# Two and three extra picked tiles by turns in the last layer of a graph network

## The diff under test

In the last layer an odd iteration has three extra picked tiles of quad 1 and an even one two, so GpSimd gathers one tile of that quad in odd iterations and two in even ones. The third tile goes to the second picking bank, and its mask is a second VectorE multiply. The loops of TensorE, VectorE and GpSimd over the last layer walk pairs of iterations, with the first and the last two outside the loop. The row of extra codes, its buffer and the one-hots are 384 elements wide instead of 256; VectorE compares 128 of them in layers 0 to 3 (384 in the closing iteration of layers 1 to 3) and 384 in the last layer, where it compared 256 in all five.

```diff
-XT = 2
+XE = 2
+XT = 3
+PAIRS = (NIT - 2) // 2
 CW = 2 * QE + XT * P
...
-def extra(layer, it):
+def extra(layer, it, odd):
     if first_layer(layer):
         return 0 if opening(it) else XF
-    return XT if layer is LAST else 1
+    if layer is LAST:
+        return XT if odd else XE
+    return 1
+
+def widest(layer, it):
+    if first_layer(layer):
+        return XF
+    return XT if layer is LAST or closing(it) else 1
...
+def peeled_pairs(engine, body):
+    for u in range(U):
+        body(0, u, 0, 0)
+    with engine.Fori(0, PAIRS, 1) as pair:
+        for odd in (1, 0):
+            for u in range(U):
+                body(pair * 2 + (2 - odd), u, pair, odd)
+    for it in range(2 * PAIRS + 1, NIT):
+        for u in range(U):
+            body(it, u, (it - 1) // 2, it % 2)
...
-                        for k in range(extra(layer, it) if u == XQ else 0, QT):
+                        for k in range(extra(layer, it, odd) if u == XQ else 0, QT):
                             pool.indirect_dma_start(
...
-                    for t in range(extra(layer, it)):
+                    for t in range(extra(layer, it, odd)):
                         for j in range(JG):
                             for c in range(PIECES):
                                 last = nc.tensor.matmul(
-                                    pz[0][:, t * ZW:(t + 1) * ZW], pickx[:, j, t * P:(t + 1) * P],
+                                    pz[t // 2][:, t % 2 * ZW:(t % 2 + 1) * ZW], pickx[:, j, t * P:(t + 1) * P],
...
-                        last = nc.vector.tensor_scalar(pickx[:, j, :], codex[:, :], jbase[:, j:j + 1], None, ALU.is_equal)
+                        last = nc.vector.tensor_scalar(pickx[:, j, 0:w * P], codex[:, 0:w * P], jbase[:, j:j + 1], None, ALU.is_equal)
...
-                    nc.vector.tensor_tensor(
-                        zm[:, 0:nx, :, :], pz[0][:, 0:nx * ZW].rearrange("p (t b f) -> p t b f", t=nx, f=F),
-                        hotbx[:, 0:nx, :].unsqueeze(3).to_broadcast([P, nx, BG, F]), ALU.mult).then_inc(s_zmx, 1)
+                    for c in range(0, nx, 2):
+                        k = min(2, nx - c)
+                        last = nc.vector.tensor_tensor(
+                            zm[:, c:c + k, :, :], pz[c // 2][:, 0:k * ZW].rearrange("p (t b f) -> p t b f", t=k, f=F),
+                            hotbx[:, c:c + k, :].unsqueeze(3).to_broadcast([P, k, BG, F]), ALU.mult)
+                    last.then_inc(s_zmx, 1)
...
-                peeled_ends(pe, last)
+                peeled_pairs(pe, last)
...
-                peeled_ends(dve, last)
+                peeled_pairs(dve, last)
```

More of the change, by code:

```diff
@@ L97, in closing, with rows_landed @@
     return isinstance(it, int) and it == NIT - 1
-def extra(layer, it):
+def extra(layer, it, odd):
     if first_layer(layer):
         return 0 if opening(it) else XF
-    return XT if layer is LAST else 1
-def rows_landed(layer, it, u):
+    if layer is LAST:
[5 more added lines that the diff above has]
+    return XT if layer is LAST or closing(it) else 1
+def rows_landed(layer, it, u, pair, odd):
     if u != XQ:
@@ L114, in rows_landed @@
     if layer is LAST:
-        return (first + (DEPTH - 1) * NIT * (QT - 1) + (it + 1) * (QT - XT)) * 16
+        first += (DEPTH - 1) * NIT * (QT - 1) + QT - XE
+        if opening(it):
+            return first * 16
+        first += QT - XT if odd else 2 * QT - XT - XE
+        return pair * ((2 * QT - XT - XE) * 16) + first * 16
     return ((layer - 1) * NIT + it + 1) * (16 * (QT - 1)) + first * 16
@@ L730, in layer_gathers, with gathers @@
                     pool.nop(nofuse=True)
-                    def gathers(it, u):
+                    def gathers(it, u, odd):
                         if u % HQ == 0:
@@ L743, in layer_gathers @@
                     for u in pooled(layer):
-                        gathers(0, u)
-                    with pool.Fori(1, NIT, 1) as it:
+                        gathers(0, u, 0)
+                    if layer is not LAST:
+                        with pool.Fori(1, NIT, 1) as it:
+                            for u in pooled(layer):
+                                gathers(it, u, 0)
+                        return
+                    with pool.Fori(0, PAIRS, 1) as pair:
+                        for odd in (1, 0):
+                            for u in pooled(layer):
+                                gathers(pair * 2 + (2 - odd), u, odd)
+                    for it in range(2 * PAIRS + 1, NIT):
                         for u in pooled(layer):
-                            gathers(it, u)
+                            gathers(it, u, it % 2)
                 layer_gathers(0)
@@ L1173, in pick_tile, with pick_extra @@
                     last.then_inc(s_z[k], 1)
-                def pick_extra(layer, it):
+                def pick_extra(layer, it, odd):
                     pe.wait_ge(s_pickx, layer * NIT + it)
@@ L1183, in pick_extra, with pick_next_extra @@
                                 last = nc.tensor.matmul(
-                                    pz[0][:, t * ZW:(t + 1) * ZW], pickx[:, j, t * P:(t + 1) * P],
+                                    pz[t // 2][:, t % 2 * ZW:(t % 2 + 1) * ZW], pickx[:, j, t * P:(t + 1) * P],
                                     pieces[:, j, c, :], start=j == 0 and c == 0, stop=j == JG - 1 and c == PIECES - 1)
                     last.then_inc(s_zx, 1)
-                def pick_next_extra(layer, it, u):
+                def pick_next_extra(layer, it, u, odd):
                     if u == U - 2 and not closing(it):
-                        pick_extra(layer, it + 1)
+                        pick_extra(layer, it + 1, 1 - odd)
                 def pick_rows(layer, it, u):
@@ L1201, in pick_ahead @@
                     pe.wait_ge(s_pieces, layer + 1)
-                    pick_extra(layer, 0)
+                    pick_extra(layer, 0, 0)
                     for t in range(QT):
@@ L1224, in first @@
                     half_steps(0, it, u, KD, w3p, True)
-                    pick_next_extra(0, it, u)
+                    pick_next_extra(0, it, u, 0)
                 peeled_ends(pe, first)
@@ L1241, in middle @@
                         half_steps(layer, it, u, KD, w3p, True)
-                        pick_next_extra(layer, it, u)
+                        pick_next_extra(layer, it, u, 0)
                     peeled_ends(pe, middle)
@@ L1247, in fast, with last @@
                 pick_ahead(LAST)
-                def last(it, u):
+                def last(it, u, pair, odd):
                     pick_rows(LAST, it, u)
@@ L1254, in last @@
                     half_steps(LAST, it, u, A8, wmp, False)
-                    pick_next_extra(LAST, it, u)
-                peeled_ends(pe, last)
+                    pick_next_extra(LAST, it, u, odd)
+                peeled_pairs(pe, last)
                 flush(LAST, A8, wmp, False)
@@ L1533, in bias2, with spread @@
                                             b2t[:, :].unsqueeze(1).to_broadcast([P, QT, KD]), ALU.add).then_inc(s_z2, 1)
-                def spread(layer, it, u):
+                def spread(layer, it, u, pair, odd):
                     g = layer * NQ + it * U + u
@@ L1545, in spread @@
                     else:
-                        dve.wait_ge(s_xj[u], rows_landed(layer, it, u))
+                        dve.wait_ge(s_xj[u], rows_landed(layer, it, u, pair, odd))
                         if u == XQ and not (first_layer(layer) and opening(it)):
@@ L1625, in reduce_picked, with compare_extra, reduce_extra @@
                                             axis=AX.X, op=ALU.add).then_inc(s_xr[k], 1)
-                def compare_extra(n):
+                def compare_extra(n, w):
                     dve.wait_ge(s_codex, (n + 1) * 16)
                     for j in range(JG):
-                        last = nc.vector.tensor_scalar(pickx[:, j, :], codex[:, :], jbase[:, j:j + 1], None, ALU.is_equal)
+                        last = nc.vector.tensor_scalar(pickx[:, j, 0:w * P], codex[:, 0:w * P], jbase[:, j:j + 1], None, ALU.is_equal)
                     last.then_inc(s_pickx, 1)
-                def reduce_extra(layer, it):
+                def reduce_extra(layer, it, odd):
                     n = layer * NIT + it - 1
-                    nx = extra(layer, it)
+                    nx = extra(layer, it, odd)
                     nc.vector.tensor_tensor(
@@ L1649, in reduce_extra, with picked @@
                                             axis=AX.X, op=ALU.add).then_inc(s_xrx, 1)
-                def picked(layer, it, u):
+                def picked(layer, it, u, odd):
                     if u == 3:
-                        compare_extra(layer * NIT + it)
+                        compare_extra(layer * NIT + it, widest(layer, it))
                     elif u == 7 and not closing(it):
-                        reduce_extra(layer, it + 1)
+                        reduce_extra(layer, it + 1, 1 - odd)
```

(20 more changed lines are left out.)

## The program it belongs to

```python
edge_index = jnp.stack([src, dst])
h = jnp.maximum(_layernorm(x, axis=-1), 0.0)
x = x + _L0_gnn_ref(h, edge_attr_6, ...)        # four layers
h = jnp.maximum(_layernorm(x, axis=-1), 0.0)
x = x + _L1_gnn_ref(h, edge_index, edge_attr_8, weight_matrix, bias, 12500)

def _L1_gnn_ref(x, edge_index, edge_attr, weight_matrix, bias, num_nodes):
    src = edge_index[0]
    dst = edge_index[1]
    x_j = x[src]
    msg = jnp.einsum('ea,aoi,ei->eo', edge_attr, weight_matrix, x_j)
    aggr = jax.ops.segment_sum(msg, dst, num_segments=num_nodes)
    return jax.nn.relu(aggr + bias)
```

## Where the time went without the edit

| what | value |
|---|---|
| median of 3 runs | 15225.7 us (15223.92 to 15229.69) |
| the profiled execution's own time | 15216.96 us |
| its span | 15215.2 us |
| TensorE busy | 14656.3 us, 96% |
| VectorE busy | 9958.1 us, 65% |
| GpSimd busy | 11289.6 us, 74% |
| mean granted TensorE clock | 0.992 |

### One profiled run, no edit

How to read it: one execution, slowest core, us unless ns; L and a number is a source line. 1 busy time by engine, 2 the same in 40 slices (tenths; PEclk the granted TensorE clock), 3 DMA queues, 4 the chain that set the end, 5 groups by cost and what they waited for, 6 DMA issues and landing times.

```text
span 15215.2 us, 501450 instructions
## 1 busy us (share of the span) xinstructions
PE 14656.3 (96%) x173278; PEld 13816.6 (91%) x173278; DVE 9958.1 (65%) x29605; ACT 3668.8 (24%) x11159; POOL 11289.6 (74%) x11947
## 2 busy tenths in 40 slices
PE   7999999999999999999999999999999989999998
PEld 6888888888999999999999999999999988888887
DVE  6555665556666666666666666666666666666666
ACT  3444444442111111111111111111111123333332
POOL 6777777776777777767777776777777767777777
PEclk9999999999999999999999999999999999999999
DMA  4443444444444444444444444444444431111121
GB/s 115 104 103 102 104 105 103 103 104 100 92 91 92 92 92 92 91 95 92 91 93 91 92 92 95 92 92 92 92 92 92 91 65 25 24 24 24 24 25 30
DMA packets 1502549, 1260.60 MB, mean 83 GB/s; under 512 B 656842, under 2 KB 1070529, under 8 KB 1502109
## 3 DMA queue, kind: packets, MB, share of 16 engines
q1 hardware_dynamic: 1119538, 1159.83, 26.9%
q0 software_dynamic: 381856, 98.43, 10.9%
q10 hardware_dynamic: 1072, 1.25, 0.0%
HBM read 979.53 MB, written 278.73 MB: 83 GB/s over the span
## 4 chain that ended last, share of the span: by engine, by line
PE 77%; POOL 11%; issue 7%; DVE 3%; DMA 1%; DVEq 0%; POOLq 0%; ACT 0%; SPq 0%; ACTq 0%
PE pz L1170 22%; PE pm L1084 18%; PE ph L1170 17%; POOL xj L738 11%; PE pz L1183 7%; PE ph L1062 4%; PE phalf L1106 3%; PE phalf L1072 3%; PE phalf L1103 1%; PE ph L1056 1%; DMA xj<-table,idxh 1%; PE phalf L1113 1%; DVE xb L1552 1%; PE phalf L1118 1%; DVE zm L1618 0%
## 5 line engine op out<-in xcount | busy, mean ns | idle before, releaser
L738 POOL DMA_INDIRECT xj<-table,idxh x11919 | 11279.6, 946 | 3897.8 <-issue 3462.7
L1170 PE MATMUL pz<-pieces,pick 128*128 128x224 bf16 x42420 | 4404.0, 259 | 0.0
L1170 PEld LDWEIGHTS pz<-pieces,pick 128*128 128x128 bf16 x42420 | 3992.3, 99 | 167.4 <-issue 108.7
L1084 PE MATMUL pm<-xb,h2e 128*128 128x96 f32 x25856 | 3466.4, 277 | 177.3 <-DVE xb L1552 177.3
L1170 PE MATMUL ph<-pieces,pick 128*128 128x224 bf16 x33936 | 3531.5, 260 | 0.0
L1084 PEld LDWEIGHTS pm<-xb,h2e 128*128 128x128 f32 x25856 | 3153.0, 192 | 260.8 <-DVE xb L1552 238.1
L870 ACT COPY mom<-pm 128x384 f32<-128x384 f32 x3232 | 1543.1, 477 | 7616.8 <-PE pm L1084 7614.3
L1170 PEld LDWEIGHTS ph<-pieces,pick 128*128 128x128 bf16 x33936 | 3222.4, 99 | 79.8 <-issue 16.7
L1552 DVE TENSOR_TENSOR xb<-xj,phot 128x384 f32<-128x384 f32 x4040 | 2204.3, 546 | 664.3 <-DMA xj<-table,idxh 627.0
L1603 DVE TENSOR_SCALAR pick<-code,jbase 128x512 bf16<-128x512 f16 x6377 | 1956.7, 376 | 0.0
L1551 DVE COPY hot<-phot 128x24 f32<-128x24 f32 x3232 | 588.9, 182 | 1458.4 <-DMA xj<-table,idxh 1272.4
(11 more groups left out here) (138 smaller groups left out, 8519.7 us busy)
## 6 DMA issues: line engine op xcount, KB each, us to landing
h2e<-h_d SPq DMA_DIRECT2D x2428, 256.0 KB
h_d<-h2e SPq DMA_DIRECT2D x812, 256.0 KB, 3.2
xj<-table,idxh POOLq DMA_INDIRECT x11919
code<-code_d SPq DMA_DIRECT2D x912, 128.0 KB
a_d<-a6s SPq DMA_DIRECT2D x309, 144.0 KB
at6x<-a_d SPq DMA_DIRECT2D x204, 216.0 KB
codex<-code_d SPq DMA_DIRECT2D x506, 64.0 KB
idxh<-in_src_h SPq DMA_DIRECT2D x1012, 8.0 KB
```

The costliest lines, as they stand in the source:

```text
L738: pool.indirect_dma_start(xj[:, u, k, 0:F], None, table[:, :], bass.IndirectOffsetOnAxis(ap=idxh[:, u // HQ, u % HQ * QT + k:u % HQ * QT + ...
L1084: last = nc.tensor.matmul(pm[u % 2][0:n, t * F * S:(t + 1) * F * S], lhs(t), xb[:, u % 4, t, :, :].rearrange("p i s -> p (i s)"), start=Tr ...
L1170: last = nc.tensor.matmul(pzk[k][t // 2][:, t % 2 * ZW:(t % 2 + 1) * ZW], pick[:, k, j, t * P:(t + 1) * P], pieces[:, j, c, :], start=j == ...
```

## Measured

About level: a run takes 0.28% less time than it did.

The kernel with the change takes 15183.85 us (median of 10 runs, 15181.72 to 15188.82) beside 15225.58 us before (10 runs, 15223.64 to 15229.69). The ratio is 0.9972, with a 95% interval of 0.9964 to 0.9981: 41.7 us, or 0.27%, faster. The profiled execution took 15182.2 us, and its span is 15180.5 us.

The account below looks back on a forecast made before the run. GpSimd's gathers and TensorE were both to limit a last-layer pair at 53.7 us, about 54.1 us with gaps, against 55.0 before; 0.9 us saved in each of 50 pairs, 45 us, gives 15,181 us, range 15,158 to 15,213.

Parts of the forecast that it names:

- The gathers set the pace of the last layer: Last layer: GpSimd's gathers, 1.249 us each, set the pace; one fewer takes a pair of iterations from 55.0 to 53.7 us.
- TensorE's idle time in the last layer was slack: Last layer: TensorE's 3.5 us idle in a pair can take up most of the added tile's 2.1 us.
- The rival: Last layer: idle time comes from VectorE handshakes; pair up to 2.1 us longer, about 15,330 us; slower by over 0.2%: 0.09.
- A pair of 54.1 us, 0.9 us saved: Last layer: a pair of iterations falls from 55.0 to about 54.1 us, saving 45 us over 50 pairs.
- TensorE needs 53.7 us a pair and so reaches its limit together with GpSimd: Last layer: TensorE's 51.6 us busy plus 2.1 us for the added tile equals the gathers' 53.7 us a pair.
- 0.4 us above its limits: Last layer: a pair at about 54.1 us, not 53.7 us, because not all gaps close where two engines have no slack.
- VectorE's comparisons don't count, and the first four layers keep their time: VectorE, busy 68% in the last layer and 67% in middle ones, sets no pace; first four layers' time unchanged.

## Afterwards

### Why the prediction held, and where one of its steps missed

The forecast was 15,181 us with a range of 15,158 to 15,213 us; 15183.85 us was measured. The main cause of the gain is the one gather that GpSimd no longer issues in each of 50 odd iterations of the last layer, where the gathers set the pace. With that gather dropped alone, and no third tile picked, the kernel took 15172.0 us beside 15221.1 us on the same chip. With the third tile taken back, and the new loops and narrower one-hots kept, it took 15222.9 us.

*The gathers set the pace of the last layer.* Shown. Before, 1601 gathers filled 2000 us, 1.249 us each, while GpSimd waited 6.7 us in 1500 us for TensorE. A gather's row of 0.94 us isn't its end: in the trace of the kernel after, rows landed 2.3 us after the start of the gather that brought them. The Trainium skill (Perfetto Trace Analysis, DMA Instruction — SWDGE (GPSIMD)) says of the row of a DMA issued by GpSimd that it ends with the writing of the descriptors and not with the movement of the data; the trace agrees that the row ends before the data has landed, with 0.94 us beside 2.31 us.

*TensorE's idle time in the last layer was slack.* Shown for the greater part. The rival, under which it came from handshakes with VectorE and the kernel would take about 15,330 us, fell: with the third tile picked while its gather was kept, 2.0 us of matmuls were added to a pair, and it became 0.27 us longer, while TensorE's idle time fell from 3.4 to 1.8 us (15232.0 us). The forecast wrote 3.5 us of idle time before the change; its own rows give 55.0 - 51.6 = 3.4 us.

*A pair of 54.1 us, 0.9 us saved.* The pace in the last layer is 54.12 us, 0.85 us less than before. The two single changes add up to it: the dropped gather alone took 1.09 us off a pair, and the third tile alone, with its gather kept, put 0.27 us on; together that is 0.82 us.

*TensorE needs 53.7 us a pair and so reaches its limit together with GpSimd.* This step missed. TensorE still idles 1.0 us in a pair of 54.12 us. What it needs can be worked out from the kernel with three extra tiles in every iteration, where it never idles: 55.05 us a pair, less one tile of 2.02 us (a tile's piece in the chain of waits), is 53.0 us. The forecast took 51.6 us of busy time and 2.1 us for a tile, both from rows of a stretch in which TensorE often ran dry; with the same kernel and tile price its work before was 55.05 - 2 x 2.02 = 51.0 us. So that 54.1 us was met is in part luck: the forecast allowed 0.4 us above its limits because two engines would be full, and TensorE was not. Of these 0.4 us, 0.17 us were there with the gather dropped alone (43 gathers at 1.253 us instead of 1.249 us), for a reason that stays open, and 0.24 us came with the third tile.

What the third tile costs is mainly a wait that the forecast did not have (an iteration walks quads 0 to 7). Once in every pair GpSimd must wait, before the first gather of quad 4, for the moments of quad 7 of the even iteration, and on TensorE the three extra tiles (63 matmuls, 6.05 us) and one more tile come ahead of these. The profile books the wait as issue time, but the gather starts 0.78 or 0.79 us after these moments have ended in all 27 pairs of 1500 us, together 4.8 us above the usual 0.30 us each, which is 0.17 us a pair; with the gather dropped and the third tile not picked, such a wait came once. The path of a pair thus runs through both engines: 41.3 to 41.4 us from that gather to the last gather of quad 6 in the even iteration, then 12.6 to 12.7 us of landing, spreading, moments and tiles until the next such gather. That is 53.9 to 54.1 us, above the 53.7 us of the gathers and the 53.0 us of TensorE. In three of the pairs GpSimd idled 0.8 us more, for a reason that stays open.

*VectorE's comparisons don't count, and the first four layers keep their time.* The middle layers had 2370 gathers in 3000 us in both kernels, while VectorE's busy time there fell from 2002 to 1981 us. The loops and one-hots alone gave a ratio of 1.0000 (0.9991 to 1.0009). In the profiled executions the last layer began 5.3 us later than before, and no run takes this difference apart.

*How far the trade goes.* One more tile in every pair, three extra in all iterations, gave the whole gain back: 15230.7 us, with TensorE busy all the time and GpSimd waiting 99.3 us in 1500 us for moments. The change stands near the point where the limit passes from one engine to the other.

### What to carry to other kernels

Price a trade between two engines in the stretch where it acts, per repeating unit of the loop: here 1.25 us less for GpSimd against 2.0 us more for TensorE was a gain, because GpSimd set the pace and TensorE idled 3.4 us in the unit. The next step of the same trade can lose all of it, so work out how far the other engine is from its limit before taking it. Look also for a path that runs through both engines once in the unit: here it took 54.0 us, more than either engine alone. An engine's need is better read from a variant in which it never idles, since busy time summed up in a stretch with gaps came out larger here: 51.6 us for what took 51.0 us when TensorE was full.

### What the runs showed of the hardware that had not been expected

Matmuls of 128x224 in bf16 with a weight load each ran at 6.05 us / 63 = 96.0 ns in an unbroken series, where the group's busy time gives 284.5 us / 2877 = 98.9 ns. The Trainium skill (TensorE: Matmul & The Clock Gate, Back-to-back issue gap) gives N / 2.4 + 2.5 ns for an isolated matmul, an estimate of 95.8 ns at 224 columns, and for a stream of weight loads and matmuls 81 ns at 128 columns and 131 ns at 512. The trace agrees with the first within 0.2 ns, though this is a stream, and lies between the other two, at a granted clock of 1.00 of 2.4 GHz in the stretch.

When TensorE set the pace and was busy all the time, its weight loads were busy 1776.47 of 2000 us, 89%. The Trainium skill (Perfetto Trace Analysis, Identifying the Most-Contended Engine) judges TensorE's headroom by the arithmetic done against the peak and by the busy share of weight loads, rather than by that of matmuls. Taken as room in this schedule, the weight loads' 89% would have misled: TensorE waited for nothing and GpSimd waited for it, as the matmuls' 100% told; the measurement decides.

From the end of the matmuls that a waiting gather needed to the start of the gather's row, 0.78 or 0.79 us passed: 27 times in 1500 us with the change and 55 times with three extra tiles in every iteration.
